# A two-layer graph network on one core: the edge list in 24 chunks, and new places for the pulls and for W1's sums

### What does this kernel compute?

```python
h = relu(layernorm(x));  xp = (h @ W0).reshape(N, 4, 256)
a_src, a_dst = (xp * att_src).sum(-1), (xp * att_dst).sum(-1)      # scores, N x 4
alpha = softmax over each dst of leaky_relu(a_src[src] + a_dst[dst], 0.2)   # with self loops
x = x + relu(segment_sum(xp[src] * alpha, dst) + bias)
h = relu(layernorm(x));  hw = h @ W1
e = exp(-leaky_relu((hw @ a_l)[src] + (hw @ a_r)[dst], 0.1))
x = x + elu(segment_sum(e * hw[dst], src) / (segment_sum(e, src) + 1e-5))
```

### What was edited?

The edges are cut into 24 chunks of 17 blocks of 128 instead of 25 of 16 (two of the 25 shared the first step; now each step has one). GpSimd starts the five pulls after it has split the scores of tile 1, not before tile 0, and the list work moves from step 6 to step 4. W1's sums start at step 11 instead of 17, one a step instead of two, the last two behind the steps; its loads stand behind every second load of x from tile 13 on. The rank terms' rows are padded from 67 to 68 elements.

```diff
--- before.py
+++ after.py
@@ -67,11 +67,11 @@
 PITCH = LINES * LINE
 
 
-BLK = 400
+BLK = 408
 EJ = 4
 EQ = BLK // EJ
 EPAD = BLK * P
-CHUNKS = 25
+CHUNKS = 24
 CW = EPAD // CHUNKS
 CB = BLK // CHUNKS
 PAD_NODE = 4095
@@ -185,8 +185,9 @@
     AHEAD = 4
     COUNTED = 2 * SPAN
     FOLD = NWP // 2
-    LIST_STEP = 6
-    VA_STEP = 17
+    LIST_STEP = 4
+    PULL_STEP = 1
+    VA_STEP = 11
     STEP = RUN // PULL
     ROOT = float(D) ** 0.5
     CONSTS = 23
@@ -239,7 +240,7 @@
         earlier = sb("earlier", [P, CB, CB], F16)
         counts = [sb(f"counts{k}", [P, NWP], F16) for k in range(AHEAD)]
         looked = sb("looked", [P, CB, NWP], F16)
-        terms = sb("rank_terms", [P, CB, FOLD + CB], F16)
+        terms = sb("rank_terms", [P, CB, FOLD + CB + CB % 2], F16)
         rank = sb("rank", [P, CB])
         bases = sb("bases", [NWP, CHUNKS + 1])
         starts = sb("starts", [NWP, CHUNKS], U32)
@@ -394,6 +395,11 @@
                 size = TAIL if i == TILES - 1 else P
                 sp.dma_start(xt[k][0:size, :], rows(x, i, size)).then_inc(x_in[k], 16)
 
+            def load_w1(k):
+                if k >= 2:
+                    sp.wait_ge(va_scored, 2 * k - 2)
+                sp.dma_start(w_t[k % 2][:, :], w1[k * P:(k + 1) * P, :]).then_inc(w1_in[k % 2], 16)
+
             load(0)
             sp.wait_ge(pads_set, 2)
             for e_sb, e_in in ((d_i, dst), (s_i, src)):
@@ -427,14 +433,13 @@
                 .then_inc(last_in, 16)
             for i in range(2, TILES):
                 load(i)
-                if i == VA_STEP - 2:
+                if i == LIST_STEP + 8:
                     sp.wait_ge(list_turned, 2)
                     sp.dma_start(a_bc[:, :, :].rearrange("p k n -> p (k n)"), a1.to_broadcast([P, 2 * D])).then_inc(a1_in, 16)
-                if VA_STEP <= i and i - VA_STEP < KC:
-                    k = i - VA_STEP
-                    if k >= 2:
-                        sp.wait_ge(va_scored, 2 * k - 2)
-                    sp.dma_start(w_t[k % 2][:, :], w1[k * P:(k + 1) * P, :]).then_inc(w1_in[k % 2], 16)
+                if i >= VA_STEP + 2 and (i - VA_STEP) % 2 == 0:
+                    load_w1((i - VA_STEP - 2) // 2)
+            for k in range((TILES - VA_STEP - 1) // 2, KC):
+                load_w1(k)
             sp.wait_ge(va_kept, 1)
             sp.dma_start(va_d, va_rows[:, :]).then_inc(va_out, 16)
             sp.wait_ge(va_out, 16)
@@ -483,19 +488,23 @@
                 then(pool.tensor_tensor(rest[:, 1, :], rest[:, 0, :], parts16[:, :, 1], ALU.subtract), rest_done)
                 then(pool.tensor_copy(parts16[:, :, 2], rest[:, 1, :]), score_split)
 
+            def pull():
+                pool.wait_ge(pull_ready, 1)
+                pool.wait_ge(pack_out, 16 * (EJ + 1))
+                for j in range(1 + RUNS):
+                    cols = slice(OWN * P + (j - 1) * RUN, OWN * P + j * RUN) if j else slice(0, OWN * P)
+                    pool.indirect_dma_start(
+                        out=pulled[:, cols], out_offset=None, in_=pack_d,
+                        in_offset=bass.IndirectOffsetOnAxis(ap=pull_idx[:, j:j + 1], axis=0),
+                        bounds_check=last_pull, oob_is_err=False).then_inc(pulled_in, 16)
+
             pool.wait_ge(empty_out, 32)
-            pool.wait_ge(pull_ready, 1)
-            pool.wait_ge(pack_out, 16 * (EJ + 1))
-            for j in range(1 + RUNS):
-                cols = slice(OWN * P + (j - 1) * RUN, OWN * P + j * RUN) if j else slice(0, OWN * P)
-                pool.indirect_dma_start(
-                    out=pulled[:, cols], out_offset=None, in_=pack_d,
-                    in_offset=bass.IndirectOffsetOnAxis(ap=pull_idx[:, j:j + 1], axis=0),
-                    bounds_check=last_pull, oob_is_err=False).then_inc(pulled_in, 16)
             for i in range(TILES):
                 for c in chunks_of(i - 3):
                     scatter(c)
                 split_scores(i)
+                if i == PULL_STEP:
+                    pull()
             for c in chunks_of(TILES - 3) + chunks_of(TILES - 2) + chunks_of(TILES - 1):
                 scatter(c)
             pool.wait_ge(scattered, 16 * CHUNKS)
@@ -851,7 +860,7 @@
                 dve.wait_ge(looked_up, c + 1)
                 then(dve.tensor_tensor(terms[:, :, 0:FOLD], looked[:, :, 0:FOLD], looked[:, :, FOLD:NWP], ALU.add),
                      place_math)
-                then(dve.tensor_reduce(rank[:, :], terms[:, :, :], axis=AX_X, op=ALU.add), place_math)
+                then(dve.tensor_reduce(rank[:, :], terms[:, :, 0:FOLD + CB], axis=AX_X, op=ALU.add), place_math)
                 then(dve.tensor_tensor(place_f[:, :], rank[:, :], way[:, cols], ALU.mult), place_math)
                 then(dve.tensor_tensor(place[:, :], place_f[:, :], way0[:, cols], ALU.add), place_math)
                 then(dve.tensor_tensor(at_spot[:, :, :], along(place[:, :], SPAN), across(spots[:, :], SPAN),
@@ -878,13 +887,13 @@
                 dve.scalar_tensor_tensor(out=run[k][:, :], in0=packed_at(c)[:, 0:SPAN], scalar=float(FIELD),
                                          in1=run[k][:, :], op0=ALU.mult, op1=ALU.add).then_inc(runs_done, 1)
 
-            def score_w1(k):
+            def score_w1(n):
+                k, j = divmod(n, 2)
                 dve.wait_ge(a1_in, 16)
                 dve.wait_ge(w1_in[k % 2], 16 * (k // 2 + 1))
-                for j in range(2):
-                    then(dve.tensor_tensor_reduce(out=w_prod[:, :], in0=w_t[k % 2][:, :], in1=a_bc[:, j, :], scale=-1.0,
-                                                  scalar=0.0, op0=ALU.mult, op1=ALU.add,
-                                                  accum_out=va[:, j * KC + k:j * KC + k + 1]), va_scored)
+                then(dve.tensor_tensor_reduce(out=w_prod[:, :], in0=w_t[k % 2][:, :], in1=a_bc[:, j, :], scale=-1.0,
+                                              scalar=0.0, op0=ALU.mult, op1=ALU.add,
+                                              accum_out=va[:, j * KC + k:j * KC + k + 1]), va_scored)
 
             dve.memset(eps[:, :], LN_EPS).then_inc(eps_set, 1)
             for k in range(2):
@@ -954,10 +963,12 @@
                     list_by_dst()
                 if i == LIST_STEP + 3:
                     place_by_dst()
-                if VA_STEP <= i and i - VA_STEP < KC:
+                if i >= VA_STEP:
                     score_w1(i - VA_STEP)
             for j in range(2):
                 multiply_scores(TILES - 1, j)
+            for n in range(TILES - VA_STEP, 2 * KC):
+                score_w1(n)
             for c in chunks_of(TILES - 3):
                 keep_run(c)
             merge_shared()
```

### What does the profiler show before the change?

One profiled execution on the slowest core, in us unless ns is written; L12 is line 12 of the kernel. 1 busy time (PEld: TensorE's weight loads), 2 busy tenths in 40 slices (PEclk: granted clock), 3 DMA queues, 4 the chain that ended last, 5 costly groups with the idle time before them and its releaser, 6 DMA issues. The chain is left out here.

```text
span 1805.5 us, 30036 instructions
## 1 busy us (share of the span) xinstructions
PE 1461.8 (81%) x11473; PEld 895.5 (50%) x11473; DVE 1157.3 (64%) x2472; ACT 542.6 (30%) x1226; POOL 1010.4 (56%) x1059
## 2 busy tenths in 40 slices
PE   5599999766388777777777787359999999999996
PEld 4487787555144444434444444215555455454554
DVE  6799998867467777777777777543444444444442
ACT  6366675443011222122122122122222222222221
POOL 0211121112777777777777772177777777777750
PEclk9799999888588888899889878779999999999998
DMA  6122232211999999999999995499999999999981
GB/s 225 53 77 75 97 98 74 86 66 52 393 406 397 401 393 401 391 400 408 402 388 405 406 397 192 170 409 407 408 402 397 409 401 405 399 400 407 401 341 60
DMA packets 166917, 546.00 MB, mean 302 GB/s; under 512 B 31317, under 2 KB 36278, under 8 KB 166414
## 3 DMA queue, kind: packets, MB, share of 16 engines
q0 software_dynamic: 128032, 418.01, 59.1%
q1 hardware_dynamic: 35138, 112.10, 16.6%
q10 hardware_dynamic: 3600, 13.93, 1.9%
HBM read 537.50 MB, written 54.83 MB: 328 GB/s over the span
## 5 line engine op out<-in xcount | busy, mean ns | idle before, releaser
L1192 POOL DMA_INDIRECT ring<-layer_rows,idx x360 | 389.8, 1083 | 141.7 <-issue 102.4
L1773 POOL DMA_INDIRECT ring<-layer_rows,idx x368 | 379.1, 1030 | 112.1 <-issue 111.8
L1322 PE MATMUL acc<-ring,weight 128*32 128x256 f32 (+1 forms) x3600 | 303.4, 447 | 4.2 <-DVE weight L1464 4.2
L1835 PE MATMUL acc<-ring,weight 128*32 128x512 f32 x1568 | 200.6, 618 | 30.3 <-ACT weight L1783 30.3
L1322 PEld LDWEIGHTS acc<-ring,weight 128*32 128x32 f32 (+1 forms) x3600 | 144.5, 131 | 116.4 <-issue 67.9
L1429 DVE TENSOR_REDUCE highest<-wide 128x4 f32<-128x512 f32 x125 | 85.2, 682 | 148.9 <-PE wide L1276 148.0
L1917 DVE TENSOR_TENSOR weight<-neg_al,ring 128x128 f32<-128x128 f32 x100 | 29.2, 292 | 228.2 <-DMA ring<-layer_rows,idx 204.8
L1783 ACT ACTIVATE weight<-weight 128x128 f32<-128x128 f32 x125 | 38.8, 310 | 444.0 <-DVE weight L1922 444.0
L1867 PE MATMUL mm_l<-w_high,hT_high 128*128 128x512 f32 x400 | 165.9, 415 | 1.8 <-DVE y L1949 1.8
L647 PE MATMUL mm<-w_high,hT_high 128*128 128x512 f32 x400 | 166.4, 416 | 0.2 <-DVE w_low L737 0.2
L480 POOL CAST row_l<-a_src 128x4 bf16<-128x4 f32 x25 | 10.3, 412 | 275.6 <-ACT products L544 275.6
(11 more groups left out here) (287 smaller groups left out, 2702.9 us busy)
## 6 DMA issues: line engine op xcount, KB each, us to landing
layer_rows<-row_l ACTq DMA_DIRECT2D x25, 544.0 KB, 2.7
layer_rows<-row_l SPq DMA_DIRECT2D x25, 544.0 KB
x<-xb SPq DMA_DIRECT2D x25, 512.0 KB
x1t<-x SPq DMA_DIRECT2D x25, 512.0 KB
xt<-in_x_dram SPq DMA_DIRECT2D x24, 512.0 KB
xb<-in_x_dram SPq DMA_DIRECT2D x24, 512.0 KB
own<-layer_rows SPq DMA_DIRECT2D x24, 512.0 KB
out_dram<-y SPq DMA_DIRECT2D x24, 512.0 KB
```

The lines of the kernel that those rows point to most:

```text
L1192: pool.indirect_dma_start(out=ring[:, t % 2, blocks(c), :][:, q, :], out_offset=None, in_=lines_of(table0), in_offset=bass.IndirectOffsetO ...
L1322: last = pe.matmul(acc[t % 2][k * n:(k + 1) * n, h, :], by[:, k, h, :], ring[:, t % 2, blocks(c), h * C:(h + 1) * C][:, k, :], start=c == ...
L1773: pool.indirect_dma_start(out=fetched(t, c)[:, q, :], out_offset=None, in_=lines_of(table1), in_offset=bass.IndirectOffsetOnAxis(ap=idx, a ...
L1835: last = pe.matmul(acc[t % 2][q * wide:(q + 1) * wide, f * HALF:(f + 1) * HALF], weight[t % 2][:, c, q * wide:(q + 1) * wide], fetched(t, ...
```

### What were the times without the change?

| what | us |
|---|---|
| median of three runs (lowest to highest) | 1807.4 (1805.68 to 1808.19) |
| time of the profiled execution, its span | 1807.17, 1805.5 |
| busy in the span: PE, DVE, ACT, POOL | 1461.8, 1157.3, 542.6, 1010.4 |
| DVE busy in 250 to 300, 300 to 350, 350 to 400 us | 48.06, 39.75, 31.49 |
| PE busy in the same stretches | 50.00, 39.38, 36.39 |
| granted TensorE clock, share of full speed, in the same stretches | 1.00, 0.90, 0.84 |
| pull indices handed to GpSimd (VectorE's step 1) | 69.86 |
| start of VectorE's last instruction of the first stage | 442.63 |

### What did the forecast say?

VectorE was taken to set the first stage's pace. Gains 24 + 6 + 10 less 14 of growth made 26 us, taken as 23 for returning idling: 1784 us, range 1773 to 1797.

### Faster or slower?

The edit saved 1.7% of the run time.

The kernel after takes 1776.76 us (median of four runs, 1773.97 to 1778.99) against 1807.41 us: ratio 0.9833, 95% interval 0.982 to 0.9846, so 30.6 us less. The profiled span fell from 1805.5 to 1776.6 us.

What follows compares the result with a forecast made beforehand.

Steps and rivals of the forecast that it cites:

- That VectorE sets the pace: First stage: VectorE was busy 48.06 of 50 us between 250 and 300 us, the rest being gaps behind its operations.
- 24 us for W1's loads: SyncE's queue, first stage: x's loads, held behind W1's waits, went out 21.3 us apart instead of 16.6; five steps lose 24 us.
- 6 us for the pulls: GpSimd's wait for pull indices held ScalarE 24.6 us, but only 6 us of VectorE's own idling was counted as gain.
- 10 us back for the chunk that goes: VectorE, first stage: one chunk less saves 9.4 us busy, about 9.9 with gaps, entered as 10 us.
- 14 us of growth for the others: VectorE, first stage: 24 chunks grow by a sixteenth, costing 0.6 us each, 14 us in all.
- Some idling will return where TensorE, nearly full at the old step, and VectorE meet: First stage: returning idling where the two engines meet cuts the summed gain from 26 to 23 us.

### Why was the prediction right in its direction, and what it mis-sized?

The forecast was 1784 us and faster; it came out at 1776.8, inside the range of 1773 to 1797, with a gain of 30.6 us where 23 were forecast.

**The main cause.** SyncE issues its loads in order, and each load of W1 stood, with a wait for VectorE's sums, ahead of the next tile of x. While it waited, x's tile was not asked for; ScalarE had no tile to normalise, and VectorE, which sets the pace, idled 26.3 us in five steps. With W1's loads moved three tiles later in SyncE's order and nothing else, the kernel took 1779.3 us instead of 1805.8, 26.5 us less. With the whole rest of the change and W1's part as before it took 1804.4 us. So the order of the loads is the cause, and not that W1's sums come one a step.

The Trainium skill, "DMA: Bandwidth & Descriptors", section "Anatomy of one DMA — SWDGE (gpsimd) path", says that the DMA engines never wait on a semaphore, and that a wait is served by the sequencer that issues, before it dispatches. The trace agrees for SyncE's loads: before, the load of x went out 0.4 us behind W1's each of the five times, as at 384.57 after 384.19, however long W1's wait had been.

**That VectorE sets the pace: right.** After, it is busy 48.0 to 48.3 of every 50 us between 100 and 400 us, and idle time gained less work added (34.5 less 3.0 us) comes within 0.4 us of the 31.15 us by which it ends the stage earlier.

**24 us for W1's loads: the right mechanism, some 3 us short.** VectorE idled 26.3 us there, 3.7 us in each of four steps and 11.5 us in the last, in which x's last tile of 53 rows took 12.2 us to come instead of 4.4. Moving the loads alone ended the stage 27.0 us earlier. The term came from loads 21.3 us apart and a step of 16.6 us that two sums would need, 14.1 us and the sums. The 14.1 was an average over a stretch that held 10.3 us of VectorE's waits of another kind (6.5, 1.9 and 1.9 us). Where there were none, from 225 to 280 us, its steps were 13.44 us long, and with two sums in them 15.98 us once the loads were moved. Five times 21.3 less 15.98 is 26.7 us.

**6 us for the pulls: right in kind and about right in size.** The step was that VectorE would only get back its own idling behind ScalarE's wait of 24.6 us. The pulls moved alone gave 4.8 us by the times and 7.4 us by VectorE's last instruction, not 24.6.

**10 us back for the chunk that goes, 14 us of growth for the others: near as work, wrong as what the path gets back.** The chunks' groups rose by 2.9 us, where 14 less 10 was 4. But the 24 chunks alone made the kernel 7.3 us slower (1813.1 us). The second chunk of the first step had filled waits, so VectorE came to the fifth tile of x only 4.1 us earlier without it (77.92 for 82.03 us), not 10, and each later step was 0.5 us longer (13.97 for 13.44).

Nor do the 24 chunks pay beside the later pulls. They do remove a wait of 4.4 us for a scatter that appeared when the pulls were moved alone. Yet with the pulls moved and 25 chunks the kernel took 1801.0 us (ten runs, 1799.6 to 1804.8); with the 24 chunks as well, and the list work two steps earlier, 1804.4 (ten runs, 1801.7 to 1809.5). W1's new order with the later pulls and 25 chunks was not run, so whether it is faster than the kernel after stays open.

**"Some idling will return where TensorE, nearly full at the old step, and VectorE meet": wrong.** The forecast took 3 us off for it. Nothing returned: VectorE waited 0.2 us between 60 us and the end of the stage. TensorE came to wait for VectorE instead, 11.4 us in 8 waits between 300 and 440 us. The windows of the kernel after, 50 us each (span, then busy time of PE, PEld, DVE, ACT and POOL with instruction counts, granted clock, DMA share, GB/s):

```profile
250.00:300.00 50.00, 43.59 (x297) 35.94 (x297) 48.23 (x76) 29.24 (x83) 10.49 (x19) 1.00 0.30 107
300.00:350.00 50.00, 45.18 (x305) 37.65 (x306) 48.30 (x76) 30.95 (x86) 9.92 (x18) 1.00 0.20 71
350.00:400.00 50.00, 45.50 (x290) 37.63 (x289) 48.32 (x76) 25.01 (x87) 12.25 (x24) 1.00 0.16 57
```

TensorE was indeed full at the old step, 50.00 of 50 us in 250 to 300 us. But the new step is longer: with a sum of W1 in each and longer chunks it is 15.23 us, of which TensorE is busy 13.6 us on average in these 150 us, about as much as the old step of 13.44 us held. The granted clock of these stretches, 1.00, 0.90 and 0.84 before, is now 1.00 throughout, that is the 2.4 GHz level; before, it fell in the stretches in which TensorE waited for VectorE, 32.3 us between 300 and 440 us:

```profile
PE aux L671 <- DVE parts L863: 32.3, 6, 11.6
```

**What the sum owes to luck.** By VectorE's last instruction the new order of W1's loads alone ends the stage 27.0 us earlier, the change without W1's part 3.8 us, and the whole 31.15 us, so these two nearly add up. Inside the 3.8 us, which by the times (1.4 us) cannot be told from zero, the forecast of 2 us (6 and 10 less 14) is near by luck: the later pulls alone gave 7.4 us, the chunks alone took 7.9, and the 4.4 us for the scatter, which no term of the forecast had, came and went between them. The gain above the forecast is mostly the 3 us that the term for W1 was short and the 3 us of idling that did not return.

### What carries over to other kernels?

In a queue that issues in order, as SyncE's here, a load with an unmet wait holds up the loads behind it: put it where its wait is already met, and look at the distance between loads, not at the load that waits. To price a change where several engines wait for each other, add up the busy and idle time of the one that sets the pace; a wait of 24.6 us on another engine was worth 5. Work taken from a step in which that engine waits anyway gives back less than its busy time: a chunk of some 10 us gave 4. Take the length of a step from steps without waits, and measure each part of a change by itself: the 24 chunks cost 7.3 us alone and showed no gain beside the later pulls.

### What did the runs show of the hardware?

The last tile of x has 53 rows, and before it took longer to come than a full one: issued at 384.57 us, it let ScalarE begin at 396.73, 12.2 us later, while the tile of 128 rows issued at 305.50 let it begin at 309.90, 4.4 us later. The DMA view of before, 384.5 to 397 us in 40 slices, shows W1's rows at up to 419 GB/s and then the tail at 26 GB/s for some 7.8 us (25 slices of 0.31 us):

```profile
GB/s 0 0 236 105 354 406 419 171 13 0 0 0 26 26 26 26 26 26 26 26 26 26 26 26 26 26 26 26 26 26 26 26 26 26 26 26 26 13 0 0
```

53 rows of 4 KB are 0.217 MB, and at 26 GB/s they take 8.3 us, close to that. The Trainium skill, "DMA: Bandwidth & Descriptors", section "Why a DMA increments its semaphore by 16 and not by 1", says that a transfer is spread over the largest number of DMA engines, up to 16, that divides the outer sizes of both its sides, which for 53 rows is one. No run here loaded the tail in another shape. After the change the same load is issued at 339.72 us, early enough that no engine waits for it; before, VectorE's wait in that step was 11.5 us, in each of the four others 3.7.
